# Layer-0 feed forward of a two-layer decoder: from all experts on all tokens to tokens sent to their two experts in 39 tiles

### What is the reference?

```
x = layernorm(x + attention(x))              # A: 16 heads, window 64
x = layernorm(x + cross_attention(x, ctx))   # B
x = layernorm(x + ffn(x))                    # C: the stage that changes
x = layernorm(x + low_rank_attention(x))     # D
x = layernorm(x + wkv(x, ctx))               # E
x = layernorm(x + mixture(x))                # F: 4 of 16 experts

# C: 2048 tokens of 256 features, 8 experts (176 wide), 2 chosen, shared expert 704 wide
shared = silu_and_mul(x @ shared_gate_up_w.T) @ shared_down_w.T
shared = shared * sigmoid(x @ shared_gate_w.T)
probs = softmax(x @ gate_w.T)
routing_weights, selected = top_k(probs, 2)
for e in range(8):
    w_e = where(selected == e, routing_weights, 0).sum(-1)
    combined += w_e[:, None] * (silu_and_mul(x @ w13[e].T) @ w2[e].T)
out = shared + combined
```

### What does the change do?

Stage C is written anew. The router runs for all blocks first, from which a list of rows for each tile of 128 token slots is made (39 tiles, each of one expert). X is stored to memory as `rows`, with the gate weights behind each row. The shared expert has its up products turned: hidden features as rows, 512 tokens as columns, 24 units of up and 16 units of down. `order()` sets how the units, the steps of routing and the tiles follow each other on PE, ACT and DVE alike: 14 units among the steps of routing, 22 among the tiles, the rest behind them. A tile's up product runs in step i, its turning in step i+1 and its down product in step i+2, in plain float32. Its weights are loaded into one of `RW = 3` buffers, which lie over the raw weights of the shared expert. The two partial sums in memory are read back and added at the end. Two tables move from the start of stage F to the loads of stage B.

```diff
 def ffn(nc, room, A, X, ident, eps):
+    TILES = (S * TOP + E * (P - 1)) // P
+    RW, RX, RY = 3, 6, 4
+    OW2, WROW = KC * 2 * W, KC * 2 * W + 2 * D
...
+    flat = up[:].rearrange("p c n -> p (c n)")
+    w = [flat[:, 0:WROW], flat[:, WROW:2 * WROW], down[:].rearrange("p c n -> p (c n)")[:, 0:WROW]]
...
+    FIRST, HOLD = 14, 5
+    def order():
+        shared = shared_order()
+        yield ("route", 0)
+        for n, unit in enumerate(shared[:FIRST]):
+            yield unit
+            if n < 7:
+                yield ("route", n + 1)
+            if n == 9:
+                yield ("route", 8)
+        rest, last = shared[FIRST:-HOLD], shared[-HOLD:]
+        for i in range(TILES + 2):
+            yield ("tile", i)
+            for n in range(i * len(rest) // (TILES + 2), (i + 1) * len(rest) // (TILES + 2)):
+                yield rest[n]
+        for unit in last:
+            yield unit
...
+        def _(sp):
+            sp.dma_start(rows[0:S, 0:D].rearrange("(b p) d -> p b d", b=B),
+                         X[:].rearrange("p (b d) -> p b d", b=B)).then_inc(rows_stored, 16)
...
+            sp.wait_ge(owner_int_ready, 1)
+            for i in range(TILES):
+                reached(sp, edown_done, i - RW + 1)
+                e = sp.value_load(owner_int[0:1, i:i + 1], min_val=0, max_val=E - 1)
+                sp.dma_start(w[i % RW], A["f_wb"][bass.ds(e, 1)].rearrange("o p n -> (o p) n")).then_inc(
+                    w_loaded[i % RW], 16)
+            for n in range(2):
+                sp.wait_ge(y_added[n], 16 * ((TILES + 1 - n) // 2))
+            for n in range(4):
+                half = lines[n // 2][:].rearrange("p b t -> p (b t)")[:, n % 2 * Q * D:(n % 2 + 1) * Q * D]
+                for k, to in enumerate((ctx[:, n * Q * D:(n + 1) * Q * D], half)):
+                    sp.dma_start(to.rearrange("p (b d) -> p b d", b=Q),
+                                 acc[k][n * Q * P:(n + 1) * Q * P].rearrange("(b p) d -> p b d", b=Q)).then_inc(
+                                     x_back[n], 16)
...
+        def _(pool):
...
+            for i in range(TILES):
+                if i + RX - 1 < TILES:
+                    gather(i + RX - 1)
+                scatter(i)
...
+        def _(pe):
+            def shared_up(n):
...
+                reached(pe, gg_ready, n)
                 for c in range(KC):
+                    r = split_product(nc, g_ps[0:m], (up_hi[:, c, at:at + m], up_lo[:, c, at:at + m]),
+                                      (xT_hi[:, c, cols], xT_lo[:, c, cols]), c == 0, c == KC - 1)
+                r.then_inc(g_made, 1)
+                reached(pe, h_ready, n)
+                for c in range(KC):
+                    r = split_product(nc, u_ps[0:m], (up_hi[:, c, SW + at:SW + at + m], up_lo[:, c, SW + at:SW + at + m]),
+                                      (xT_hi[:, c, cols], xT_lo[:, c, cols]), c == 0, c == KC - 1)
+                r.then_inc(u_made, 1)
...
+            def tile(i):
+                if i == 0:
+                    turn(0)
+                if i + 1 < TILES:
+                    turn(i + 1)
+                if i < TILES:
+                    j = i % RW
+                    w13 = w[j][:, 0:OW2].rearrange("p (c n) -> p c n", c=KC)
+                    pe.wait_ge(w_loaded[j], 16 * (i // RW + 1))
+                    pe.wait_ge(xT_copied, i + 1)
+                    if i == 0:
+                        pe.wait_ge(slot_ready, 1)
+                    reached(pe, hid_ready, i)
+                    for c in range(KC):
+                        m = nc.tensor.matmul(h_ps[:, 0:2 * W], xT[i % 2][:, c], w13[:, c], start=(c == 0), stop=(c == KC - 1))
+                    m.then_inc(eup_made, 1)
+                if 1 <= i < TILES + 1:
+                    pe.wait_ge(hid_ready, i)
...
+                    for c in range(2):
+                        m = nc.tensor.transpose(hT_ps[:, c * P:(c + 1) * P], hid[(i - 1) % 2][:, c * P:(c + 1) * P], ident[:])
+                    m.then_inc(hid_turned, 1)
+                if i >= 2:
+                    n = i - 2
+                    w2 = w[n % RW][:, OW2:WROW].rearrange("p (c n) -> p c n", c=2)
+                    pe.wait_ge(ehT_copied, n + 1)
+                    reached(pe, y_ready, n)
+                    nc.tensor.matmul(e_ps[:, 0:D], ehT[n % 2][:, 0], w2[:, 0], start=True, stop=False)
+                    nc.tensor.matmul(e_ps[:, 0:D], ehT[n % 2][0:W - P, 1], w2[0:W - P, 1], start=False,
+                                     stop=True).then_inc(edown_done, 1)
...
+            for n in range(4):
+                dve.wait_ge(x_back[n], 32)
+                part_of = slice(n * Q * D, (n + 1) * Q * D)
...
+                nc.vector.tensor_tensor(half, half, ctx[:, part_of], ALU.add).then_inc(x_summed, 1)
+                dve.wait_ge(x_summed, n + 1)
+                nc.vector.tensor_tensor(X[:, part_of], X[:, part_of], half, ALU.add).then_inc(added, 1)
+                dve.wait_ge(added, n + 1)
+                for b in range(n * Q, (n + 1) * Q):
+                    norm.moments_of(dve, b)
             norm.vector_part(dve)
```

More of the change, by code:

```diff
@@ L101, with __init__ @@
     SHARE = 9
[L103 to L106, removed]
+    def __init__(self, nc, room, X, eps, rows=True):
+        self.nc, self.X, self.eps, self.in_loop = nc, X, eps, rows
+        if rows:
+            self.row = room.sb("row", [P, D])
+            self.moments = room.sb("moments", [P, 6])
         self.all_moments = room.sb("all_moments", [P, B, 6])
@@ L904, in ffn @@
[L904 to L925, removed]
@@ L932, in ffn @@
[L932 to L953, removed]
-    with nc.Block() as block:
+    E, TOP, W, SW = 8, 2, 176, 704
+    S, NT = B * P, 512
+    NGR, TB = S // NT, NT // P
+    TILES = (S * TOP + E * (P - 1)) // P
+    COLS = TILES + TILES % 2
+    PERE = S // P
+    ROW = D + E
+    PAD = E + 8 - TOP
+    PAIRS = B // 2
+    RW, RX, RY = 3, 6, 4
+    ROUND = float(3 * 2 ** 22)
+    OW2, WROW = KC * 2 * W, KC * 2 * W + 2 * D
+    Q = B // 4
@@ new lines, in ffn @@
+    CH = [(at, min(P, SW - at)) for at in range(0, SW, P)]
+    NC = len(CH)
+    RING = NC + 2
+    rows = nc.dram_tensor("c_rows", [S + 2 * P, ROW], F32, kind="Internal").ap()
+    acc = [nc.dram_tensor(f"c_acc{n}", [S + 2 * P, D], F32, kind="Internal").ap() for n in range(2)]
+    up, down = room.early["up"], room.early["down"]
+    w_router, tri, tab = room.early["f_router"], room.early["m_tri"], room.early["m_tab"]
+    iota = tab[:, 0:P]
+    ids = tab[:, P:P + B]
+    limits = tab[:, P + B:P + B + PERE]
@@ new lines, in ffn @@
+    minus_ids = tab[:, P + B + PERE:P + 2 * B + PERE]
+    padrow = tab[:, P + 2 * B + PERE:P + 2 * B + PERE + COLS]
+    up_hi, up_lo = (room.sb(f"up_{n}", [P, KC, 2 * SW], F32R) for n in ("hi", "lo"))
+    down_hi, down_lo = (room.sb(f"down_{n}", [P, NC, D], F32R) for n in ("hi", "lo"))
+    xT_hi, xT_lo = (room.sb(f"xT_{n}", [P, KC, S], F32R) for n in ("hi", "lo"))
+    xr = [room.sb(f"xr{j}", [P, KC, 2, P]) for j in range(2)]
+    hT_hi, hT_lo = ([room.sb(f"hT_{n}{j}", [P, NT], F32R) for j in range(RING)] for n in ("hi", "lo"))
@@ new lines, in ffn @@
+    th = room.sb("th", [P, NT])
+    hT = [room.sb(f"hT{j}", [P, NT]) for j in range(2)]
+    ctx = room.early["ctx"]
+    xg = [ctx[:, j * ROW:(j + 1) * ROW] for j in range(RX)]
+    AT = RX * ROW
+    y = [ctx[:, AT + j * D:AT + (j + 1) * D] for j in range(RY)]
+    AT += RY * D
+    col = ctx[:, AT:AT + TOP * B * COLS].rearrange("p (n c) -> p n c", c=COLS)
+    lines = [room.sb(f"line{k}", [P, B, P]) for k in range(TOP)]
+    flat = up[:].rearrange("p c n -> p (c n)")
+    w = [flat[:, 0:WROW], flat[:, WROW:2 * WROW], down[:].rearrange("p c n -> p (c n)")[:, 0:WROW]]
@@ new lines, in ffn @@
+    ones = room.sb("ones", [P, P])
+    zero = room.sb("zero", [P, D])
+    first = room.sb("first", [P, E * B])
+    first8 = room.sb("first8", [P, B * E])
+    logits = room.sb("logits", [P, B, E + 1])
+    peak = room.sb("peak", [P, B])
+    below = room.sb("below", [P, B, E])
+    expd = room.sb("expd", [P, B, E])
+    sgate = room.sb("sgate", [P, B])
+    total = room.sb("total", [P, B])
+    inverse = room.sb("inverse", [P, B])
+    probs = room.sb("probs", [P, B, PAD])
+    best = room.sb("best", [P, B, 8])
@@ new lines, in ffn @@
+    places = room.sb("places", [P, B, 8])
+    left = room.sb("left", [P, B, PAD])
+    chosen = room.sb("chosen", [P, B, E])
+    gates = room.sb("gates", [P, B, E])
+    by_e = room.sb("by_e", [P, E, B])
+    upto = room.sb("upto", [P, E, B])
+    earlier = room.sb("earlier", [P, E, B])
+    rank = room.sb("rank", [P, B, E])
+    choice = room.sb("choice", [P, B, E])
+    over = room.sb("over", [P, E, PERE])
+    count = room.sb("count", [P, E])
+    ends = room.sb("ends", [P, E])
+    base = room.sb("base", [P, E])
@@ new lines, in ffn @@
+    slot = room.sb("slot", [P, E, B])
+    at_k = room.sb("at_k", [P, TOP, B, E])
+    place = room.sb("place", [P, TOP * B])
+    part = room.sb("part", [P, TOP * B])
```

(339 more changed lines are left out.)

308 lines of the change are left out of this document (164 added, 144 removed).

### What did one profiled run look like?

The page is one execution under the profiler, slowest core; times in us unless marked ns, Lnnn a source line. Parts: engine busy times, 40 slices in busy tenths (PEclk is TensorE's granted clock), DMA queues, the critical chain, the costliest instruction groups (busy, mean ns, idle before and its releaser), DMA issues. The chain is left out here.

```text
span 1935.6 us, 33933 instructions
## 1 busy us (share of the span) xinstructions
PE 1565.1 (81%) x10768; PEld 1310.1 (68%) x10768; DVE 1297.5 (67%) x3401; ACT 884.0 (46%) x2232; POOL 515.1 (27%) x454
## 2 busy tenths in 40 slices
PE   5799999999997289999679999997721378888881
PEld 4688888888886145555369999995511267777770
DVE  5566666666666677777376666664689667666664
ACT  4454555555454167776643333334444253333331
POOL 2223223232321121110020000001254106766661
PEclk8899999999999599999889999997965558999995
DMA  5200000000000532321000000001000138999995
GB/s 190 83 0 0 0 0 0 0 0 0 0 0 1 176 103 75 75 76 52 1 1 1 0 0 0 0 1 44 1 0 0 65 112 269 285 292 296 273 283 148
DMA packets 61041, 140.43 MB, mean 73 GB/s; under 512 B 6816, under 2 KB 43952, under 8 KB 58768
## 3 DMA queue, kind: packets, MB, share of 16 engines
q1 hardware_dynamic: 45344, 117.69, 18.7%
q0 software_dynamic: 15168, 21.37, 5.4%
q10 hardware_dynamic: 432, 0.20, 0.0%
HBM read 112.73 MB, written 25.97 MB: 72 GB/s over the span
## 5 line engine op out<-in xcount | busy, mean ns | idle before, releaser
L288 POOL TENSOR_TENSOR A_qk<-A_t 128x512 f32<-128x512 f32 x128 | 168.0, 1312 | 424.6 <-DVE A_t L463 424.6
L841 DVE TENSOR_REDUCE B_negmax<-bank 128x2 f32<-128x512 f32 x256 | 164.7, 687 | 54.1 <-PE bank L763 51.1
L174 PE MATMUL bank<-A_wqkv_hi,A_xT_hi 128*128 128x512 f32 x384 | 170.2, 443 | 17.9 <-DVE A_wqkv_lo L473 17.9
L690 ACT ACTIVATE B_pr<-bank 128x512 f32<-128x512 f32 x256 | 147.7, 602 | 64.0 <-PE bank L754 61.9
L1875 PE MATMUL bank<-F_xT,F_w 128*128 128x128 f32 x1264 | 158.4, 279 | 2.6 <-DMA F_w<-in_m_wb 2.3
L997 ACT ACTIVATE all_ctx<-bank 128x176 f32<-128x176 f32 (+2 forms) x176 | 58.0, 330 | 214.2 <-PE bank L176 207.1
L176 PE MATMUL bank<-A_wqkv_hi,A_xT_lo 128*128 128x512 f32 x384 | 154.1, 401 | 0.0
L1875 PEld LDWEIGHTS bank<-F_xT,F_w 128*128 128x128 f32 x1264 | 150.8, 196 | 4.8 <-DMA F_w<-in_m_wb 4.0
L175 PE MATMUL bank<-A_wqkv_lo,A_xT_hi 128*128 128x512 f32 x384 | 153.1, 399 | 0.0
L1712 POOL DMA_INDIRECT acc<-all_ctx,F_index x79 | 126.1, 1596 | 73.3 <-ACT all_ctx L1786 36.5
L174 PE MATMUL bank<-C_up_hi,C_xT_hi 128*128 128x352 f32 (+2 forms) x352 | 123.6, 351 | 13.3 <-POOL C_down_lo L968 10.3
(11 more groups left out here) (326 smaller groups left out, 4269.0 us busy)
## 6 DMA issues: line engine op xcount, KB each, us to landing
F_w<-in_m_wb SPq DMA_DIRECT2D x79, 770.0 KB, 6.1
all_ctx<-in_wqkv SPq DMA_DIRECT2D x8, 768.0 KB, 4.2
spread<-B_part SPq DMA_DIRECT2D x16, 384.0 KB, 2.8
BC_up<-in_f_up SPq DMA_DIRECT2D x1, 4224.0 KB, 13.6
all_ctx<-in_ctx SPq DMA_DIRECT2D x2, 2048.0 KB, 7.6
B_KS<-spread SPq DMA_DIRECT2D x16, 192.0 KB
B_QS<-spread SPq DMA_DIRECT2D x16, 192.0 KB
BC_down<-in_f_down SPq DMA_DIRECT2D x1, 2176.0 KB, 18.3
```

Source lines behind the costliest of these rows:

```text
L174: nc.tensor.matmul(out, s_hi, m_hi, start=start, stop=False)
L288: nc.gpsimd.tensor_tensor(qk[:, i], t1[:, i], t2[:, i], ALU.add).then_inc(rotated[i], 1)
L690: nc.scalar.activation(pr[h % (2 * HB)][:], s_ps[h % 2][:], ACT.Exp).then_inc(p_ready, 1)
L841: nc.vector.tensor_reduce(negmax[:, :, g], m_ps[g % 2][:], AX.X, ALU.max, negate=True).then_inc(max_ready, 1)
```

### How long did it take before?

| | us |
|---|---|
| median of 3 runs | 1943.53 |
| the profiled execution's own time | 1937.36 |
| its span | 1935.6 |
| stage C, from the first turned block to the end of its norm | about 960 to 1324 |
| PE busy in 1000 to 1300 us | 294.95 of 300.00 |
| DVE busy in the same stretch | 192.73 of 300.00 |
| ACT busy in the same stretch | 100.62 of 300.00 |
| PE busy over the span | 1565.1 (81%) |
| DVE busy over the span | 1297.5 (67%) |

### What was predicted before the run?

It took the loop in which every tile waits for one whole load as the bound. Terms of 15, 45, 248, 15, 16 and 23 us sum to 362, against some 364 before; 15 for throttling gave 1958 us, between 1895 and 2025.

### Did it help?

New time over old: 1.0474, so slower.

The changed kernel takes 2033.64 us (median of 4 runs, 2030.74 to 2036.5) against 1943.06 us: a ratio of 1.0474, with a 95% interval of 1.0445 to 1.0503. It is slower by 90.6 us. The profiled executions span 2033.7 and 1935.6 us, 98.1 us apart. Stage D begins 96.2 us later than before (its first masking of scores at 1426.90 instead of 1330.65 us), 3.5 us of that already arose ahead of stage C (the table load of stage B's norm begins at 954.90 instead of 951.44 us), and behind stage C only 1.9 us are added. So the loss lies in stage C, which took some 364 us and now takes some 456 us.

The account below looks back on a forecast made before the run.

Parts of the forecast that it names:

- That each step waits for one whole load: Stage C's tiles: a load cannot be issued before the step ahead's last matmul, with one shared-expert unit or none meanwhile.
- The price of the load: Each tile's load in stage C: 1.1 us from last matmul to issue, then an estimated 4.3 us to landing.
- The tile's own matmuls: Each tile's matmuls in stage C: about 1.5 us, from four of 256 columns taking 1.03 us in the mixture stage.
- The clock, "I add 15 us": Stage C: TensorE works less than half the time and is partly throttled, adding 15 us to the sum.
- 263 + 15: Stage C's tiles: 36 make 248 us, first three and last two add 15; then 15 us for throttling.
- Routing among fourteen units: Stage C before the tiles: routing among fourteen units of the shared expert, bound by VectorE, 45 us.
- Splitting and turning: Start of stage C, ahead of routing: 15 us.
- Reading back and norm: End of stage C, behind the tiles: about 16 us reading the sums back, 23 us of adding and norm.

### Why was the prediction wrong in size and right in direction?

The main cause of the loss: with three weight buffers and a down product that runs two steps behind the up product, all three buffers are in use until a step ends. So from the fourth tile on each load starts only when the step ahead has ended, and TensorE has one unit of the shared expert to do meanwhile, or nothing; and where it had nothing, in 17 of 36 steps, the granted clock behind the wait was 0.50 instead of 1.00. With a fourth buffer alone the kernel took 1875.8 us, against 2033.6 us with three and 1943.1 us before the change: without the exposed loads the change was worth 67 us, and these cost 158.

The forecast was 1958 us, between 1895 and 2025, slower for just this loop of loads: a step of 6.9 us, made of 1.1 us to the issue, 4.3 us to the landing and 1.5 us of matmuls. Point by point:

- **That each step waits for one whole load: right.** TensorE stood idle for 94.2 us ahead of the tiles' up products with a load as the last to come, and 3.9 us with a fourth buffer. When 36 of the 39 loads were left out, the time was the same as with the fourth buffer (1875.6 us), so it is the order that cost, not the bytes. The forecast said too that a unit of the shared expert would run within the wait, and the rows show it (0.28 us of wait left behind one).
- **The price of the load: near.** Forecast were 1.1 us to the issue and an estimated 4.3 us to the landing; the rows show 0.75 us (1132.37 to 1133.12) and 4.0 us. It was luck that this error went the other way: 0.65 us in each of 36 steps took back 23 us of what the next two points cost.
- **The tile's own matmuls, "about 1.5 us": this step failed.** It came from a row of the mixture stage, F, in which four records of 256 columns take 1.03 us, read as four products. Each plain float32 product leaves two records (a tile's up product is two products and four records), so they were two. The tile's up product (two of 352 columns) takes 1.45 us, its turning 0.38 us, its down product 0.60 and 0.70 us; with the next tile's turning, two tiles with nothing between them follow each other 2.83 us apart at full clock (in the kernel with the fourth buffer), near twice the term; from the landing of the load to the end of its down product a step takes 2.73 us. The Trainium skill, "FP8 and Floating Point Precision", section "TensorE Precision Notes", says that true FP32 takes four passes through the array. The trace agrees in size: two such products of 352 columns take 1.35 us, where float32r matmuls of that width followed each other every 0.16 us in the kernel before, so a plain product costs some four of them.
- **The clock, "I add 15 us": also mis-sized.** It was put behind the sum as an allowance; it belongs in each step whose wait nothing fills. Behind an idle of 4.4 us a step ran from 1119.73 to 1124.88, 5.15 us; with the wait filled, from 1129.64 to 1132.37, 2.73 us. The 2.42 us between them, in 17 steps, make 41 us. With spare matmuls in the wait and nothing else changed the kernel took 1997.1 us instead of 2033.6, with five steps still slow. The Trainium skill, "TensorE: Matmul & The Clock Gate", section "HAM oscillation — how this bites in real kernels", describes this pattern: a loop whose products are shorter than the wait for the next slice starts every slice cold. The trace agrees for the steps whose wait nothing filled: 2.71 us against 1.45 us for the same four records.
- Together these terms made of a step of 6.9 us one of 8.60 us (tile 3 at 1068.30 to tile 38 at 1369.39), and the tiles took 328 us instead of 263 + 15: over 36 tiles the matmuls add 44 us and the clock 26 beyond its allowance, the load gives 23 back, and the first and last steps add 3.
- **Routing among fourteen units, "45 us, bound by VectorE": wrong by 23 us.** It took 68 us (985.5 to 1053.9), with VectorE busy for 39.92 of 69 us and TensorE for 58.61, at a clock of 0.83. TensorE was the busier of the two, and its work was not priced: the 32 products that make the list of rows alone take 11.03 us in one block. How the rest divides between its work, its waits and the lowered clock was not tried. Splitting and turning took 21 us instead of 15.
- **Reading back and norm, 39 us: right**, 38 us.

The parts add up: 21 + 68 + 328 + 38 = 455 us of stage C, against the forecast's 15 + 45 + 278 + 39 = 377 us; the 78 us between them are the miss of 76 us. That the change would pay once the wait is gone is shown, not argued: with four buffers the kernel is 67 us faster than before the change.

That the stage begins 3.5 us later than before need not be the change's doing: the kernels with four buffers, with three loads and with spare matmuls have the same code ahead of the stage and reach the table load of stage B's norm at 949.89, 951.53 and 950.71 us, against 951.44 before the change and 954.90 after it. What stays open is what makes up the 23 us of the routing.

### What carries over to other kernels?

A buffer is in use from the issue of its load to the last product that reads it: count the steps of lag in the pipeline, and give it at least one buffer more than the steps in which weights are live, or every load stands alone between two steps. One more was enough here because a step and a unit (about 5.6 us) last about as long as a load from its issue to its landing (4.4 to 5.3 us there). Space for it may lie in tiles that earlier work has finished with. And price a wait on TensorE with what runs behind it: here a step behind an idle of 4.4 us ran at a granted clock of 0.50 and was 2.4 us longer, so the wait cost 6.8 us. Last, count products in the code before pricing them by records of a trace: here a plain float32 product left two.

### What did the runs show of the hardware that had not been expected?

The clock fell and came back from one step of the loop to the next: over more than 300 us the same four records took 2.71 us at a granted clock of 0.50 in 17 steps and 1.35 to 1.45 us at 1.00 in 18, mostly in turn. And in the kernel with spare matmuls five up products were still slow (1.88 to 2.55 us) though the idle just ahead of them was under 2 us, as at 1131.10, while the one at 1116.26, behind the same 1.81 us, was fast; what tells them apart was not found.
